# Five instructions of GpSimd, VectorE, ScalarE and TensorE reordered where shared expert A begins

**Trace summary.** The page is one execution under the profiler, slowest core; times in us unless marked ns, Lnnn a source line. Parts: engine busy times, 40 slices in busy tenths (PEclk is TensorE's granted clock), DMA queues, the critical chain, the costliest instruction groups (busy, mean ns, idle before and its releaser), DMA issues.

```text
span 553.2 us, 11047 instructions
## 1 busy us (share of the span) xinstructions
PE 539.1 (97%) x3129; PEld 483.9 (87%) x3130; DVE 292.1 (53%) x612; ACT 176.0 (32%) x337; POOL 262.7 (47%) x221
## 2 busy tenths in 40 slices
PE   8998899999999999999999999999999999999996
PEld 3666798998999998899999999999999999998995
DVE  3788986696686667732222222222222222168887
ACT  1443535346344431222233322222222222212211
POOL 2499987667667466543035250054443300165540
PEclk9998999999999999999999999999999999999999
DMA  8999366533534388476454846255858412479872
GB/s 304 397 342 387 122 224 252 191 133 133 190 115 171 138 308 298 173 269 209 178 180 146 329 142 232 87 184 180 298 167 321 133 57 92 146 208 330 283 228 86
DMA packets 45676, 115.62 MB, mean 209 GB/s; under 512 B 4560, under 2 KB 4816, under 8 KB 45648
## 3 DMA queue, kind: packets, MB, share of 16 engines
q1 hardware_dynamic: 32848, 62.83, 32.3%
q0 software_dynamic: 12800, 52.43, 27.3%
HBM read 78.28 MB, written 36.96 MB: 208 GB/s over the span
## 4 chain that ended last, share of the span: by engine, by line
PE 81%; DVE 5%; DMA 1%; issue 1%; ACT 1%; DVEq 0%; ACTq 0%
PE bank L1013 15%; PE bank L1015 15%; PE bank L1014 15%; PE bank L1044 8%; PE bank L1045 8%; PE bank L1046 8%; PE bank L986 4%; PE bank L1051 4%; PE bank L957 2%; PE bank L955 2%; PE bank L956 2%; DMA raw<-ys_rows,idxb 1%; DVE gtl L1314 1%; DVE st L1667 0%; DVE h L1581 0%
## 5 line engine op out<-in xcount | busy, mean ns | idle before, releaser
L1013 PE MATMUL bank<-whi,thi 128*128 (+2 forms) x368 | 122.8, 334 | 0.0
L586 POOL TENSOR_TENSOR wlo<-raw,whi 128x1408 f32 (+3 forms) x24 | 79.7, 3335 | 86.8 <-DMA whi<-w_all 77.2
L1015 PE MATMUL bank<-whi,tlo 128*128 (+2 forms) x368 | 119.2, 324 | 0.0
L1014 PE MATMUL bank<-wlo,thi 128*128 (+2 forms) x368 | 119.0, 323 | 0.0
L936 ACT ACTIVATE gth<-bank 128x384 fp32r<-128x384 f32 x51 | 25.0, 491 | 196.1 <-PE bank L1051 196.1
L1782 DVE TENSOR_TENSOR gtl<-bank,gth 128x384 fp32r<-128x384 f32 x51 | 28.4, 558 | 100.0 <-ACT gth L936 100.0
L1044 PE MATMUL bank<-whi,gth 128*128 (+1 forms) x201 | 79.7, 397 | 0.0
L1045 PE MATMUL bank<-wlo,gth 128*128 (+1 forms) x201 | 79.3, 394 | 0.0
L1046 PE MATMUL bank<-whi,gtl 128*128 (+1 forms) x201 | 79.1, 394 | 0.0
L1764 DVE TENSOR_TENSOR gbuf<-s,bank 128x352 f32<-128x352 f32 x52 | 27.0, 519 | 83.9 <-PE bank L1015 80.9
L1014 PEld LDWEIGHTS bank<-wlo,thi 128*128 128x128 f32 x368 | 69.4, 189 | 0.0
(11 more groups left out here) (224 smaller groups left out, 997.5 us busy)
## 6 DMA issues: line engine op xcount, KB each, us to landing
raw<-w_all POOLq DMA_DIRECT2D x8, 2176.0 KB, 10.5
whi<-w_all POOLq DMA_DIRECT2D x16, 704.0 KB, 11.5
h<-xs_rows SPq DMA_DIRECT2D x36, 256.0 KB, 2.8
ys_rows<-tmpa SPq DMA_DIRECT2D x36, 256.0 KB, 2.0
x_all<-wmod SPq DMA_DIRECT2D x6, 1024.0 KB, 9.4
whi<-w_all POOLq DMA_DIRECT2D x8, 768.0 KB, 4.6
hs_rows<-h SPq DMA_DIRECT2D x8, 512.0 KB, 5.3
mods<-hs_rows SPq DMA_DIRECT2D x7, 512.0 KB, 4.1
```

The costliest lines, as they stand in the source:

```text
L586: pool.tensor_tensor(wlo[:, bass.ds(off + (SH + a), b - a)], raw[:, a:b], whi[:, bass.ds(off + (SH + a), b - a)].bitcast(F32), ALU.subtrac ...
L1013: pe.matmul(dst, xh[:, j, a], wh, start=(m == 0), stop=False)
L1014: pe.matmul(dst, xh[:, j, a], wl, start=False, stop=False)
L1015: mm = pe.matmul(dst, xl[:, j, a], wh, start=False, stop=(m == KD - 1))
```

**Timings so far.**

| what | before |
|---|---|
| time, median of 3 runs | 553.73 us (553.59 to 553.76) |
| the profiled execution, its own time | 554.89 us |
| its span, granted TensorE clock | 553.2 us, 0.996 |
| busy TensorE, VectorE, ScalarE, GpSimd | 539.1, 292.1, 176.0, 262.7 us |
| 48 to 52 us: busy TensorE of 4.00 us, granted clock | 2.31 us, 0.80 |
| 52 to 56 us: busy TensorE of 4.00 us, granted clock | 3.87 us, 0.77 |
| 64 to 68 us: busy TensorE of 4.00 us, granted clock | 3.24 us, 1.00 |

**Task.**

```python
mod = (silu(c) @ wmod)                      # six rows: sa, ca, ga, sb, cb, gb
ga, gb = sign(g) * max(abs(g), 0.25)        # for each of the two
h = layernorm(x) * (1 + ca) + sa
x = x + ga * (tanh(h @ B.T) @ C.T + Dv * h)
h = layernorm(x) * (1 + cb) + sb
w, idx = top2(sigmoid(h @ gate_w.T) + router_bias)
y = sum_e w_e * (silu(h @ W1[e]) * (h @ W3[e])) @ W2[e]
y += (silu(h @ sw1.T) * (h @ sw3.T)) @ sw2.T   # shared A and shared B, half the width each
out = x + gb * y
```

**Change tried.** GpSimd: of the two instructions of `times_d(1)` the second goes behind the second norm's root; in iteration 3 the last addition of `with_d(2)` waits for the low part of pair 2's states. ScalarE: `magnitude(5)` goes ahead of `normalise(2)`; `normalise(3)` goes from behind the states' tanh into the second `hidden` of iteration 3, behind its SiLU and copy. TensorE: in iteration 3 `states` goes ahead of the waits and of the transpose of the first hidden tile. VectorE: the router's low part goes from behind `first_weights(1)` into iteration 2, between the two steps of the second norm.

```diff
--- before.py
+++ after.py
@@ -587,17 +587,19 @@
                                        whi[:, bass.ds(off + (SH + a), b - a)].bitcast(F32),
                                        ALU.subtract).then_inc(w_ready, 1)
 
-            def times_d(p):
+            def times_d(p, tiles=(0, 1)):
                 pool.wait_ge(s_t, p * 2 + 2)
                 pool.wait_ge(s_xd, p)
-                for j in range(2):
+                for j in tiles:
                     pool.tensor_tensor(tmpa[:, j, :], tbuf[:, j, :], a12[:, 0, :], ALU.mult).then_inc(s_xa, 1)
 
-            def with_d(p):
+            def with_d(p, states_split=0):
                 pool.wait_ge(s_xa, p * 2 + 2)
                 for j in range(2):
                     pool.tensor_tensor(tmpa[:, j, :], tmpa[:, j, :], a12[:, 1, :], ALU.add).then_inc(s_xb, 1)
                 pool.wait_ge(s_xb, p * 2 + 2)
+                if states_split:
+                    pool.wait_ge(s_slo, states_split)
                 xp = x_all[:, bass.ds(p * 2, 2), :]
                 pool.tensor_tensor(xp, xp, tmpa[:, :, :], ALU.add).then_inc(s_xd, 1)
 
@@ -618,7 +620,7 @@
 
             def body(it, lo, hi):
                 if lo == 2:
-                    times_d(1)
+                    times_d(1, (0,))
                 if live(2, lo, hi):
                     p = it - 2
                     pool.wait_ge(s_st2, p * 2 + 2)
@@ -627,13 +629,15 @@
                     if lo > 2:
                         pool.wait_ge(s_h2, p * 2)
                     pool.tensor_tensor(rs2[:, :], ve2[:, :], mhalf[:, :], ALU.pow).then_inc(s_rs2, 1)
+                if lo == 2:
+                    times_d(1, (1,))
                 if live(0, lo, hi):
                     first_root(it, lo)
                 if lo == 2:
                     pool.wait_ge(s_slo, 2)
                     with_d(1)
                 if lo == 3:
-                    with_d(2)
+                    with_d(2, 3)
                 if lo > 2 and live(0, lo, hi):
                     times_d(it)
                     with_d(it)
@@ -791,6 +795,8 @@
                                ACT.Copy).then_inc(s_lg, 1)
                 if lo == 3 and j == 0:
                     first_weights(2)
+                if lo == 3 and j == 1:
+                    normalise(p + 3)
                 if lo == NP + 1 and j == 1:
                     high_a(NP - 1, lo)
                 if lo == NP + 2 and j == 1:
@@ -858,7 +864,7 @@
                     hidden(p, 0, lo)
                 if live(1, lo, hi):
                     states(it - 1, lo)
-                if live(0, lo, hi):
+                if live(0, lo, hi) and lo > 3:
                     normalise(it)
                 if live(3, lo, hi):
                     hidden(it - 3, 1, lo)
@@ -896,8 +902,8 @@
             act.activation(whi_a[:, :, 0:E], gw[:, :, :], ACT.Copy).then_inc(s_gwh, 1)
             states(1, 2)
             high_a(0, 3)
+            magnitude(5)
             normalise(2)
-            magnitude(5)
             iterations(act, body, 3)
 
             def result(i, j):
@@ -1139,6 +1145,8 @@
                         pe.wait_ge(q["A", "g"], (it - 3) * 2)
                         pe.wait_ge(s_lg, (it - 3) * 2)
                     up("A", it - 3, 0, 0)
+                if lo == 3:
+                    states(it - 1, lo)
                 if live(2, lo, hi):
                     pe.wait_ge(s_x1, (it - 2) * 2 + 2)
                 if live(4, lo, hi):
@@ -1147,7 +1155,7 @@
                     pe.wait_ge(q["A", "xlo" if lo > NP else "xhi"], (it - 3) * 2 + 2)
                     pe.wait_ge(q["A", "g"], (it - 3) * 2 + 1)
                     turn_g(bank[4]).then_inc(q["A", "gt"], 1)
-                if live(1, lo, hi):
+                if live(1, lo, hi) and lo > 3:
                     states(it - 1, lo)
                 if live(3, lo, hi):
                     pe.wait_ge(s_lg, (it - 3) * 2 + 1)
@@ -1444,6 +1452,12 @@
                 dve.wait_ge(s_w0, k + 1)
                 (low_, raw_), (high_, _) = of_slot_a(wlo, wlo_a, k), of_slot_a(whi, whi_a, k)
                 dve.tensor_tensor(low_, raw_, high_.bitcast(F32), ALU.subtract).then_inc(w_ready, 1)
+
+            def router_low():
+                dve.wait_ge(l_gate, 32)
+                dve.wait_ge(s_gwh, 1)
+                dve.tensor_tensor(wlo_a[:, :, 0:E], gw[:, :, :], whi_a[:, :, 0:E].bitcast(F32),
+                                  ALU.subtract).then_inc(s_gwl, 1)
 
             def turned_low(p, lo):
                 dve.wait_ge(s_thi, p * 2 + 2)
@@ -1574,6 +1588,7 @@
                 if live(2, lo, hi):
                     p = it - 2
                     if lo == 2:
+                        router_low()
                         dve.wait_ge(s_modc, 4)
                     dve.wait_ge(s_rs2, p + 1)
                     dve.wait_ge(s_u, p * 2 + 2)
@@ -1642,10 +1657,6 @@
             sign_of(5, sign5[:, :])
             lows_a(0, 3)
             first_weights(1)
-            dve.wait_ge(l_gate, 32)
-            dve.wait_ge(s_gwh, 1)
-            dve.tensor_tensor(wlo_a[:, :, 0:E], gw[:, :, :], whi_a[:, :, 0:E].bitcast(F32),
-                              ALU.subtract).then_inc(s_gwl, 1)
             guard(5, sign5[:, :], s_gb)
             link(dve.memset(gbuf[:, F:FP], 0.0))
             body(3, 3, 3)
```

**Effect.** The edit hardly moved the run time (-0.21%).

| what | before | after |
|---|---|---|
| median of 20 runs each | 553.49 us | 552.78 us |
| lowest and highest | 552.50, 556.19 us | 551.68, 553.94 us |
| ratio after / before | | 0.9979 (95% interval 0.9969 to 0.9989) |
| the profiled execution, its own time | 554.89 us | 551.68 us |
| its span, granted TensorE clock | 553.2 us, 0.996 | 550.0 us, 1.000 |

The kernel became 0.2% faster: 0.7 us between the medians, 1.2 us by the ratio. The two differ because 3 of the 20 executions before took 555.35 to 556.19 us, which a median hardly sees; between the means of the 20 it is 1.1 us. The two profiled executions lie 3.2 us apart, more than either figure. The execution profiled before was one of the slower of its kind (554.89 us against a median of 553.49 us), the one profiled after was the fastest of its 20. So the two pages must not be subtracted and taken for the gain.

The account below looks back on a forecast made before the run. VectorE's unbroken chain from 57.1 us, not TensorE, was taken to bound the opening of shared expert A; 0.95 + 1.7 + 0.1 = 2.75 us off 553.73 us gave about 551.0 us, range 549.8 to 552.2 us.

Parts of the forecast that it names:

- VectorE's wait for the up-projection's end: Opening of shared expert A: VectorE's 0.99 us wait goes, so the product comes about 0.95 us sooner.
- the states' low part: VectorE, pair 2's states: 2.44 us beside GpSimd's pass, 0.68 us undisturbed; 1.7 us leave VectorE's chain.
- GpSimd's new wait: GpSimd's pass at 64.55 us would start only after VectorE's low part of the states, taking 1.7 us off VectorE's chain.
- The states' place: TensorE's states' products ahead of the hidden tile's turning: several us of lead, but slack while VectorE leads.
- The earlier second norm: The second root and the magnitudes give about 0.1 us through an earlier second norm.
- the magnitudes: Together with the second root, about 0.1 us through an earlier second norm.
- The router's low part: VectorE, 2.33 us behind GpSimd's 3.61 us pass; taken ahead, the next instruction waits for that pass, so VectorE gains little.
- the shift would last to the end: Behind the turn at 69.02 us TensorE is busy without a gap, so the 2.75 us should last to the end.

**Why the prediction was wrong.**

The forecast was 551.0 us (549.8 to 552.2 us), faster by 2.75 us; the kernel measured 552.78 us against 553.49 us, a ratio of 0.9979 (0.9969 to 0.9989).

Below, a turn is TensorE's transpose of a pair's normalised tiles. The turn of pair 1 and the turn of pair 2 are those of the first norm (tile `tbuf`), in iterations 2 and 3; the second and the third turn are those of the second norm (tile `h`), where iterations 4 and 5 begin. An execution is at full clock with a granted clock of 0.998 or more over its span. The filled kernel is the kernel before with two matmuls of zeros in TensorE's idle 1.69 us ahead of the first up-projection.

**The measured gain has two parts of about the same size in the mean.** The one that experiments show is that TensorE no longer stands still long enough for its clock to fall in the opening of shared expert A. Before, it fell in 31 of 93 executions; in the profiled one the matmuls behind the idle time of 1.69 us ran for 3.2 us at a granted clock of 0.50, the lower of the two levels (1.2 GHz), and started 0.30 us apart and not 0.165 us:

```profile
50.40:53.60 3.20, 3.20 (x12) 3.20 (x12) 3.06 (x7) 0.00 (x0) 2.83 (x1) 0.50 1.04 378
```

Those executions took 555.44 us in the median, the others 553.38 us, so averaged over executions the fall cost about 31/93 of 2.06 us, 0.7 us. After the change the clock fell in 0 of 32. Two matmuls of zeros in the idle time of the kernel before did the same, 0 of 12, at 553.40 us; had they no effect, 12 such executions in a row would come up less than once in a hundred times (an estimate from 62 of 93).

The other part shows at full clock, and it is what moved the median: 552.78 and 552.62 us after against 553.38 us before, 0.6 to 0.8 us. No run isolates it. By the traces it is an earlier second norm in the prologue (0.7 us) and ScalarE's second SiLU, which no longer stands behind a normalisation that waits for GpSimd (0.7 us left of 1.4 us one iteration on); both are taken up below.

**The step that failed first: the terms were taken from an execution of the less common kind and subtracted from the common median.** The prediction read 0.95 us from VectorE's wait for the up-projection's end, and 1.7 us from the states' low part (2.44 us, against 0.68 us undisturbed), and took both from 553.73 us. The profiled execution itself had taken 554.89 us. The trace of the filled kernel, which differs in nothing else, has neither: the product waits for nothing, and the low part takes 0.68 us. So 2.65 of the 2.75 us forecast are not there to be gained in two executions of three. Behind the slow up-projection VectorE and GpSimd meet in another order. The granted clock of 0.80 and 0.77 in the window of the change, and an own time 1.16 us above the median, both stood beside the profile before and were not used.

**The 1.7 us come from an edit that has nothing to do at full clock.** The prediction had GpSimd's new wait free the low part. Without that wait the changed kernel took 552.38 us, with it 552.62 us, and the traces agree: GpSimd reaches the addition at 64.5 us, the low part has ended at 63.3 us. The low part takes 1.48 us in the changed kernel, more than the 0.68 us of the kernel before with its idle time filled: it starts at 61.78 us, while GpSimd adds to `tmpa` (from 61.44 us). Where the clock falls the wait does what was forecast: in the changed kernel with the router's low part put back, profiled at low clock, GpSimd stood still for 1.73 us for it and the low part took 0.68 us, not 2.44 us. But the full change leaves no such execution (0 of 32).

**The states' place was called slack, and it is essential.** With only TensorE's states put back, TensorE stood still for 3.30 us, the clock fell in 11 of 12 executions, and the kernel took 554.29 us, slower than before by a ratio of 1.0014. With only the router's low part moved, of all the moves, it was 3.07 us, 10 of 12 and 555.32 us, a ratio of 1.0021. A lead that no data waits for still mattered.

**The earlier second norm was sized too small.** The prediction gave it and the magnitudes about 0.1 us. From the turn of pair 1 the turn of pair 2 stands 18.4 us on in the changed kernel (46.77 - 28.34), against 19.2 us in the filled kernel (47.67 - 28.49) and 19.15 us in the kernel before (47.43 - 28.28): 0.7 us sooner. GpSimd ends the root 1.7 us sooner, as only one of the two long multiplications stands ahead of it, and VectorE's wait of 0.65 us for it is gone. No run puts this move alone back. The two turns of the kernel before:

```profile
28.28 1.04 PE L986 MATMUL bank<-cst,tbuf 128*128 128x128 f32 x8
...
47.43 1.07 PE L986 MATMUL bank<-cst,tbuf 128*128 128x128 f32 x8 [0.35 <-ACT mods L880]
```

**The router's low part was read rightly**: it and the instruction behind it wait for the same GpSimd pass. In the changed kernel the guard, the instruction behind the place that the router's low part left, takes 2.88 us in its stead. Alone, this move let VectorE go on 0.1 us sooner, and the product came 0.1 us sooner at most. But that its place matters for TensorE's clock was missed: put back alone, it cost the whole gain (554.10 us, a ratio of 0.9998, 10 of 12 executions at the low clock).

**The SiLU was missed.** In the filled kernel VectorE waited 1.99 us for the second SiLU, which stood behind a normalisation that waits for GpSimd until 62.2 us. In the changed kernel the SiLU runs ahead of it, and the wait is gone. With the normalisation put back alone, the wait of 1.98 us and an idle TensorE of 2.41 us came back, the clock fell in 11 of 12 executions, and the kernel took 553.74 us, as before. The move's worth without the fall of the clock is seen in the traces alone: from the turn of pair 2 the second turn stands 17.7 us on, against 19.1 us (66.76 - 47.67) in the filled kernel, so 1.4 us sooner. The times do not confirm it: the one full-clock execution with the normalisation put back took 551.97 us, no longer than the changed kernel.

**That the shift would last to the end failed in part.** One iteration on, 0.7 of those 1.4 us are left: the third turn is 39.4 us from the turn of pair 2, against 40.1 us (87.78 - 47.67). VectorE's addition for the router's selection, 0.25 us in the filled kernel, now meets GpSimd's pass and takes 2.23 us, until 74.67 us where that pass ends at 74.64 us, and TensorE waits 0.86 us for the product behind it. Together with the 0.7 us of the prologue the third turn stands 1.4 us sooner behind the turn of pair 1 (57.9 us against 59.3 us). That agrees with the profiled executions and the other low times of the changed kernel (near 552.0 us against 553.4 us), not with its medians. The Trainium skill, "SBUF — State Buffer", section "Who interferes with whom", says that a VectorE instruction with two SBUF inputs contends with a GpSimd instruction that reads SBUF, that the shared port pair is an exclusive lock, and that issue order decides who blocks. By that rule a short VectorE addition issued during GpSimd's pass can end only once the pass has ended, and the trace agrees: it ends 0.03 us behind it here.

Open: the changed kernel's own times lie near 552.1 us (11 of 32 executions) and 552.9 us (21), both at full clock. Every profiled execution of it is of the lower kind, so where the upper kind loses 0.8 us of the 1.4 us was not seen.

**What to carry to other kernels.**

Compare the profiled execution's own time with the median, and look at the granted clock in the window of the change, before any duration in it is added up: a fall there stretches matmuls, puts the other engines in another order, and may belong to one execution in three. Closing one idle stretch of TensorE only helps if the next wait does not open a longer one: alone, the router's move lost 0.2%, and independent matmuls that seem to gain nothing can be what keeps the clock up. When VectorE and GpSimd both work from SBUF, an instruction moved out of one pass can meet the next, as the router's selection did here; follow it for an iteration before its time is booked.

**What the runs showed of the hardware.**

- The clock can fall after short idle times, in some executions and not in others: idle for 1.69 us ahead of the first up-projection, 31 of 93 executions at 0.997 or less over the whole span; for 2.41 us, 2.47 us, 3.07 us and 3.30 us, 11, 10, 10 and 11 of 12. With 1.21 us as the longest (the kernel before with the 1.69 us filled by matmuls of zeros), 0 of 12; with 0.86 us (the changed kernel), 0 of 32. All these kernels have other, shorter idle times around the long one.
- A fall costs more than the slowed matmuls. In the kernel before, at low clock, the second turn stands 21.6 us (69.02 - 47.43) behind the turn of pair 2, against 19.1 us with the idle time filled: 2.5 us, of which the up-projection's slower matmuls are 1.6 us (12 matmuls, 0.30 us apart and not 0.165 us); the rest, 0.9 us, goes with the other order in which VectorE and GpSimd meet (the states' low part takes 2.44 us and not 0.68 us).
